# Idle products and a context rounded in halves at the start of a four-layer cross-attention kernel

## The chip, the core and the metric

The kernel runs on one core of one Trainium2 chip (trn2). The metric is device time in microseconds. Each time is that of one execution; the median of three is given with its extremes. The profile is of one further execution, and its times are counted from the first instruction of the program.

The engines go by these names: PE is TensorE's matrix product, PEld its loading of the stationary operand, DVE is VectorE, ACT ScalarE, POOL GpSimd, SP SyncE.

## The reference

Four cross-attention layers follow one another on `x` (4 batches, 512 positions, 128 channels). Every layer attends to the same context `ctx` (4 batches, 77 keys, 256 channels) with 16 heads. Layers 0, 2 and 3 have heads of 64:

```python
q = x @ Wq; k = ctx @ Wk; v = ctx @ Wv                  # heads of 64
logits = einsum('bhqd,bhkd->bhqk', q, k) * 64 ** -0.5
logits = logits + col_bias        # -20 * (1 - mask) in the columns of the marked keys
out = einsum('bhqk,bhkd->bhqd', softmax(logits), v)     # joined to 1024 channels
x = out @ Wo + bo + x
```

Layer 1 normalises `x` by its root mean square first, has heads of 8, four of which share keys and values, and no bias:

```python
q = rmsnorm(x, norm_w) @ wq; k = ctx @ wk; v = ctx @ wv
x = x + softmax(q @ k.T * 8 ** -0.5) @ v @ wo
```

The marked keys (`token_indices_A`, `token_indices_B`) are inputs, so the kernel works out where they lie at run time.

## The kernel before

**Precision.** A product of the three big layers is done in three passes of a faster kind: each operand is split into an upper half (rounded, `hi`) and a lower one (`lo`, the difference), and hi·hi, hi·lo and lo·hi are added up in PSUM. ScalarE writes the upper half with a copy that rounds, and VectorE or GpSimd subtracts for the lower one. This goes for the weights (`w_hi`, `w_lo`), the context (`ctx_hi`, `ctx_lo`), the keys (`kT_hi`, `kT_lo`), the product m of keys and query weights (`m_hi`, `m_lo`), and `x`.

**Steps.** Each engine goes through a list of steps written out in a string (`TENSOR_ORDER`, `SCALAR_ORDER`, `VECTOR_ORDER`, `GPSIMD_ORDER`). A step is a name, a layer and a number: `k0.2` is the third pair of key products of layer 0, `m0.0` the first product of keys with query weights, `scores0.5` the scores of query tile 5 (128 positions by 16 x 77 keys), `shift` the bias, maximum and subtraction of such a tile on VectorE, `exp` ScalarE's exponential, `sum` the denominators on VectorE and, in GpSimd's list, the scaling by them, `turn` the transposes of the probabilities, `vw` the values times the output weights, `others` and `turned` their remaining keys, `out` the parts of an output product, `newx` the split of the new `x`, and `rows` transposes of `x` for the last layer. `split2.wk0` is the split of one piece of layer 2's weights. The strings alone set the order on each engine; waits come from semaphores that the code counts from the strings. SyncE loads weight pieces into a ring of five slots, each when the product that used the slot before is done. Accumulators of most steps rotate through three pairs of PSUM banks, and through two from the first scores on.

**The opening.** VectorE zeroes a tile and loads the indices of the marked keys. TensorE does one *idle product*, whose result nothing reads (`keep_warm`, L431, 128 by 512 columns in full fp32, which is two instructions), then two rank products of one column (L455, L456), from which VectorE makes the matrix `order` that puts marked keys first (L853 to L856). Behind the ranks stands another idle product. Eight transposes with `order` (L472) lay the context into two PSUM banks, one for each half of the 256 channels (KC = 2). A third idle product and the marks' product (L462) follow, then the first context product `k0.0` (L482): two outputs of six passes, three for each half of the channels. It waits for the whole lower half of the context:

```python
if p == 0:
    pe.wait_ge(s_dve, BY_DVE["ctx", 0, 0, 0])
```

ScalarE rounds the context in one instruction over both banks (L717), VectorE subtracts in one (L891). After four k and eight m products (L510) come the first scores (L607). The bias of the marked keys (L871 to L880) is made on VectorE before that.

Of the kernel before, what the change touches and what calls it, by code (L numbers as in the profile page):

```python
# [5 lines left out]
F32 = mybir.dt.float32  # L6
# [105 lines left out]
ctx0.0 marks0.0 k0.0 k0.1 m0.0 k0.2 k0.3 m0.1 m0.2 m0.3 m0.4 m0.5 m0.6 m0.7 v0.0 scores0.0 v0.1 scores0.1 v0.2 v0.3  # L112
scores0.2 vw0.0 vw0.1 scores0.3 vw0.2 others0.0 vw0.3 scores0.4 turn0.0 turn0.1 turn0.2 turn0.3 scores0.5 turned0.0
k1.0 turn0.4 turn0.5 scores0.6 turn0.6 turn0.7 v1.0 out0.0 scores0.7 out0.1 out0.2 turn0.8 turn0.9 scores0.8 out0.3
out0.4 out0.5 scores0.9 turn0.10 out0.6 turn0.11 turn0.12 scores0.10 turn0.13 turn0.14 turn0.15 out0.7 vw1.0
scores0.11 turn0.16 turn0.17 out0.8 out0.9 newx0.0 scores0.12 out0.10 out0.11 turn0.18 turn0.19 scores0.13 out0.12
out0.13 out0.14 turn0.20 scores0.14 turn0.21 turn0.22 turn0.23 out0.15 turn0.24 scores0.15 sums1.0 out0.16 out0.17
turn0.25 out0.18 scores1.0 turn0.26 out0.19 newx0.1 scores1.1 turn0.27 out0.20 turn0.28 out0.21 out0.22 scores1.2
turn0.29 sums1.1 out0.23 turn0.30 scores1.3 turn0.31 turn1.0 turn1.1 out0.24 out0.25 scores1.4 out0.26 out0.27 out0.28
scores1.5 turn1.2 turn1.3 out0.29 turn1.4 turn1.5 scores1.6 out0.30 out0.31 turn1.6 scores1.7 turn1.7 newx0.2 turn1.8  # L120
sums1.2 turn1.9 scores1.8 o1.0 o1.1 turn1.10 turn1.11 scores1.9 o1.2 turn1.12 proj1.0 newx0.3 scores1.10 turn1.13
turn1.14 vw1.1 vw1.2 vw1.3 scores1.11 turn1.15 turn1.16 turn1.17 o1.3 o1.4 scores1.12 sums1.3 k2.0 turn1.18 scores1.13
o1.5 turn1.19 turn1.20 proj1.1 turn1.21 scores1.14 turn1.22 k2.1 k2.2 scores1.15 turn1.23 k2.3 m2.0 o1.6 m2.1 m2.2
m2.3 m2.4 o1.7 m2.5 m2.6 o1.8 m2.7 v2.0 turn1.24 scores2.0 turn1.25 v2.1 turn1.26 turn1.27 scores2.1 v2.2 v2.3
scores2.2 turn1.28 turn1.29 proj1.2 turn1.30 scores2.3 turn1.31 turn2.0 o1.9 o1.10 o1.11 scores2.4 turn2.1 turn2.2
vw2.0 vw2.1 scores2.5 turn2.3 turn2.4 vw2.2 proj1.3 scores2.6 turn2.5 turn2.6 others2.0 vw2.3 turn2.7 scores2.7
turn2.8 out2.0 out2.1 out2.2 scores2.8 turn2.9 turn2.10 out2.3 turn2.11 turned2.0 scores2.9 out2.4 out2.5 out2.6
turn2.12 scores2.10 turn2.13 turn2.14 turn2.15 out2.7 turn2.16 scores2.11 k3.0 k3.1 scores2.12 out2.8 turn2.17 out2.9
turn2.18 out2.10 scores2.13 out2.11 turn2.19 out2.12 turn2.20 scores2.14 turn2.21 out2.13 k3.2 k3.3 scores2.15
turn2.22 turn2.23 out2.14 out2.15 m3.0 m3.1 out2.16 out2.17 out2.18 m3.2 m3.3 out2.19 m3.4 m3.5 out2.20 out2.21 m3.6  # L130
m3.7 out2.22 out2.23 turn2.24 scores3.0 turn2.25 turn2.26 v3.0 turn2.27 scores3.1 turn2.28 v3.1 v3.2 turn2.29
scores3.2 v3.3 turn2.30 others3.0 turn2.31 scores3.3 rows3.0 out2.24 vw3.0 vw3.1 scores3.4 turn3.0 out2.25 turn3.1
out2.26 turn3.2 scores3.5 turn3.3 out2.27 out2.28 out2.29 scores3.6 out2.30 turn3.4 turn3.5 out2.31 scores3.7 turn3.6
turn3.7 out3.0 turned3.0 turn3.8 scores3.8 turn3.9 out3.1 vw3.2 vw3.3 scores3.9 turn3.10 turn3.11 out3.2 out3.3
scores3.10 turn3.12 out3.4 turn3.13 out3.5 out3.6 out3.7 scores3.11 turn3.14 turn3.15 out3.8 turn3.16 turn3.17
# [12 lines left out]
turn0.25 turn0.26 newx0.1 exp1.0 turn0.27 turn0.28 turn0.29 exp1.1 sums1.1 split2.wq0 turn0.30 turn0.31 turn1.0 exp1.2
exp1.3 turn1.1 exp1.4 turn1.2 turn1.3 turn1.4 turn1.5 exp1.5 turn1.6 exp1.6 turn1.7 newx0.2 turn1.8 turn1.9 sums1.2
exp1.7 exp1.8 turn1.10 turn1.11 o1.2 turn1.12 newx0.3 exp1.9 turn1.13 turn1.14 vw1.1 vw1.2 vw1.3 newx1.0 turn1.15  # L150
exp1.10 turn1.16 exp1.11 turn1.17 sums1.3 k2.0 exp1.12 turn1.18 o1.5 turn1.19 turn1.20 turn1.21 turn1.22 exp1.13 k2.1
k2.2 turn1.23 split2.wq1 k2.3 m2.0 split2.wv0 split2.wv1 m2.1 m2.2 split2.wv2 m2.3 m2.4 m2.5 m2.6 m2.7 exp1.14 v2.0
split2.wv3 turn1.24 turn1.25 exp1.15 v2.1 turn1.26 split3.wk0 turn1.27 o1.8 exp2.0 v2.2 v2.3 exp2.1 turn1.28 turn1.29
newx1.1 turn1.30 turn1.31 split3.wk1 turn2.0 exp2.2 newx1.2 exp2.3 split3.wk2 turn2.1 turn2.2 vw2.0 vw2.1 exp2.4
turn2.3 turn2.4 o1.11 vw2.2 exp2.5 turn2.5 turn2.6 others2.0 vw2.3 exp2.6 turn2.7 newx1.3 turn2.8 turn2.9 turn2.10
exp2.7 split3.wk3 exp2.8 split3.wq0 turned2.0 turn2.11 turn2.12 turn2.13 turn2.14 exp2.9 exp2.10 turn2.15 turn2.16
k3.0 k3.1 turn2.17 exp2.11 turn2.18 turn2.19 exp2.12 turn2.20 newx2.0 exp2.13 turn2.21 k3.2 k3.3 turn2.22 turn2.23
split3.wq1 split3.wv0 split3.wv1 m3.0 m3.1 exp2.14 exp2.15 m3.2 newx2.1 m3.3 m3.4 m3.5 m3.6 m3.7 split3.wv2 turn2.24
turn2.25 turn2.26 turn2.27 v3.0 exp3.0 turn2.28 v3.1 split3.wv3 v3.2 exp3.1 turn2.29 v3.3 turn2.30 turn2.31 others3.0
# [20 lines left out]
"""  # L180
GPSIMD_ORDER = """
# [59 lines left out]
def build(nc, x, ctx, w, vectors, idx, ranks, out):  # L241
    with ExitStack() as stack:
# [874 lines left out]
```

## Time and profile before

| | |
|---|---|
| median of 3 executions | 412.25 us (411.67 to 413.46) |
| the profiled execution | 411.71 us |
| its span, first to last instruction | 409.8 us |
| busy PE / DVE / ACT / POOL | 399.5 / 351.0 / 248.1 / 218.1 us |
| PE matmul instructions | 2828 |

The span is 1.9 us shorter than the execution that it belongs to. A busy share is a mean over stages with different limits. TensorE's matmuls overlap one another at their ends, so a row of consecutive matmuls is read by its starts or by the chain of waits, which counts no time twice; the chain's pieces are merged, `x24` being 24 instructions.

### The profile page before, as it was taken

To read this page: it belongs to the slowest core of one execution; us is meant where nothing else is said; L and a number is where in the kernel's file an instruction comes from. 1 tells how busy PE (TensorE), PEld (TensorE's weight loads), DVE (VectorE), ACT (ScalarE), POOL (GpSimd) and SP (SyncE) were. 2 spreads that over 40 slices of the span, in tenths; PEclk is the share of its full clock that TensorE was granted. 3 is DMA by queue.
4 is the path that set the end of the run, shared out by engine and by line. 5 is a ranking of instruction groups with operands and counts; after the bars stand their busy time and mean duration, and the time that the engine had idled before them with its cause. 6 is when DMAs were issued, how large, how long until landed. Compare 5 with 4: busy or idle time off the path is not lost.

```text
span 409.8 us, 7095 instructions
## 1 busy us (share of the span) xinstructions
PE 399.5 (97%) x2828; PEld 304.1 (74%) x2828; DVE 351.0 (86%) x450; ACT 248.1 (61%) x401; POOL 218.1 (53%) x177
## 2 busy tenths in 40 slices
PE   8989999999999999998999999999999999999997
PEld 4878876767555656674886877877589769999997
DVE  5869999999989999997899999999578997999650
ACT  4756683655455568657769766555655745753352
POOL 1633499544846464646567528445635642654440
DMA  8331110000000000021210010101110000000000
GB/s 273 118 91 41 54 51 2 0 2 1 2 0 0 2 0 2 26 53 53 77 53 2 2 52 2 51 2 52 50 28 2 0 2 2 14 13 14 26 14 27
DMA packets 8680, 12.85 MB, mean 31 GB/s; under 512 B 942, under 2 KB 3451, under 8 KB 8648
## 3 DMA queue, kind: packets, MB, share of 16 engines
q1 hardware_dynamic: 8472, 12.02, 9.7%
q8 instruction: 23, 0.38, 0.4%
q10 hardware_dynamic: 176, 0.39, 0.3%
q14 instruction: 9, 0.07, 0.1%
HBM read 11.35 MB, written 1.05 MB: 30 GB/s over the span
## 4 chain that ended last, share of the span: by engine, by line
PE 88%; DVE 7%; ACT 3%; issue 1%; DMA 1%; DVEq 0%
PE ps L607 20%; PE ps L658 16%; PE ps L618 15%; PE ps L482 10%; PE ps L678 9%; PE ps L586 4%; PE ps L510 3%; DVE mx L918 2%; DVE prob L928 2%; PE ps L562 2%; PE ps L636 2%; ACT pT L776 2%; PE ps L528 1%; DVE tot L935 1%; PE ps L643 1%; PE ps L431 1%
## 5 line engine op out<-in xcount | busy, mean ns | idle before, releaser
L928 DVE TENSOR_TENSOR prob<-ps,mx 128x539 f32<-128x539 f32 (+1 forms) x128 | 96.3, 795 | 6.4
L918 DVE TENSOR_REDUCE mx<-ps 128x16 f32<-128x1232 f32 x64 | 92.0, 1438 | 3.0 <-PE ps L586 1.2
L776 ACT COPY pT<-ps 128x512 f32<-128x512 f32 x128 | 68.7, 591 | 38.8 <-PE ps L618 37.9
L1045 POOL TENSOR_TENSOR prob<-prob,rec 128x1024 f32<-128x1024 f32 x48 | 91.7, 1911 | 0.0
L935 DVE TENSOR_REDUCE tot<-prob 128x16 f32<-128x1232 f32 x64 | 91.1, 1424 | 0.1
L792 ACT ACTIVATE prob<-prob 128x1232 f32<-128x1232 f32 x48 | 59.2, 1240 | 31.4 <-DVE prob L928 31.2
L658 PE MATMUL ps<-pT,vw 128*128 128x512 f32 (+1 forms) x160 | 76.2, 598 | 0.0
L618 PEld LDWEIGHTS ps<-vectors_sb,prob 128*128 128x128 f32 (+1 forms) x544 | 60.6, 140 | 17.8 <-issue 14.7
L618 PE MATMUL ps<-vectors_sb,prob 128*128 128x128 f32 (+1 forms) x544 | 71.4, 274 | 0.9 <-ACT pT L776 0.6
L1043 POOL TENSOR_TENSOR rest<-prob,rec 128x208 f32<-128x208 f32 x48 | 26.5, 551 | 85.4 <-DVE rec L937 84.0
L970 POOL TENSOR_TENSOR w_lo<-w_sb,w_hi 128x512 fp32r<-128x512 f32 (+1 forms) x28 | 35.0, 1258 | 44.9 <-ACT w_hi L712 34.7
L607 PE MATMUL ps<-m_hi,xT_hi 128*128 128x512 f32 x144 | 57.1, 396 | 1.8 <-DVE prob L928 1.8
L1029 POOL TENSOR_TENSOR prob<-prob,rec 128x1232 f32<-128x1232 f32 x16 | 36.0, 2250 | 31.3 <-DVE rec L937 31.2
L607 PE MATMUL ps<-m_hi,xT_lo 128*128 128x512 f32 x144 | 51.2, 355 | 0.0
L607 PE MATMUL ps<-m_lo,xT_hi 128*128 128x512 f32 x144 | 51.1, 355 | 0.0
L782 ACT COPY pT<-ps 104x256 f32<-104x256 f32 x64 | 24.0, 376 | 32.0 <-PE ps L618 32.0
L658 PEld LDWEIGHTS ps<-pT,vw 128*128 128x128 f32 (+1 forms) x160 | 27.3, 191 | 21.0 <-issue 20.8
L678 PE MATMUL ps<-vw,pT 128*128 128x128 f32 (+1 forms) x320 | 38.4, 275 | 0.0
L678 PEld LDWEIGHTS ps<-vw,pT 128*128 128x128 f32 (+1 forms) x320 | 37.0, 192 | 0.0
L607 PEld LDWEIGHTS ps<-m_hi,xT_hi 128*128 128x128 f32 x144 | 27.1, 188 | 12.1 <-DVE prob L928 5.1
L482 PE MATMUL ps<-ctx_hi,w_hi 128*128 128x308 f32 x100 | 32.1, 321 | 0.5 <-ACT pT L776 0.5
L607 PEld LDWEIGHTS ps<-m_lo,xT_hi 128*128 128x128 f32 x144 | 27.2, 189 | 5.7 <-issue 1.6
(113 smaller groups left out, 573.0 us busy)
## 6 DMA issues: line engine op xcount, KB each, us to landing
w_sb<-in_w SPq DMA_DIRECT2D x36, 256.0 KB, 2.6
xT<-in_x SPq DMA_DIRECT2D x4, 256.0 KB, 5.5
out_x<-out_sb SPq DMA_DIRECT2D x7, 128.0 KB, 1.8
ctx_sb<-in_ctx ACTq DMA_DIRECT2D x1, 308.0 KB
w_sb<-in_w SPq DMA_DIRECT2D x2, 128.0 KB, 2.1
vectors_sb<-in_vectors SPq DMA_DIRECT2D x1, 205.5 KB, 4.8
out_x<-out_sb SPq DMA_DIRECT2D x2, 64.0 KB, 1.5
pT<-in_ranks ACTq DMA_DIRECT2D x1, 70.1 KB
```

What stands on the lines that cost most here:

```text
L482: mm = nc.tensor.matmul(ps[:, bank + u, 0:BK], part, context, start=(n == 0), stop=(n == len(passes) - 1))
L607: mm = nc.tensor.matmul(ps[:, bank, 0:n], x_, m_[:, at:at + n], start=(step == 0), stop=(step == 2))
L618: mm = nc.tensor.transpose(ps[0:rows, bank + c // 4, c % 4 * P:(c % 4 + 1) * P], source[:, at:at + rows], ident_sb)
L658: mm = nc.tensor.matmul(ps[:, OUT_BANK], vw[0:rows, b, c], pT[0:rows, b % 2, c], start=(c == 0), stop=(c == NCHUNK - 1))
L678: mm = nc.tensor.matmul(ps[:, out_bank(l, g), (t - first) * C:(t - first + 1) * C], pT[0:rows, b % 2, c, j * P:(j + 1) * P], vw[0:rows, b, c],
L776: last = nc.scalar.copy(to[:, 4 * i:4 * i + 4], ps[:, bank + i].rearrange("p (c n) -> p c n", n=P))
L792: nc.scalar.activation(prob[:, t % RING], prob[:, t % RING], ACT.Exp, scale=scale).then_inc(s_exp, 1)
L918: nc.vector.tensor_reduce(mx[:, t % RING], by_heads, AX.X, ALU.max).then_inc(s_max, 1)
L928: nc.vector.tensor_tensor(by_head(prob[:, t % RING])[:, heads], by_heads[:, heads], mx[:, t % RING, heads].unsqueeze(2).to_broadcast([P, n ...
L935: nc.vector.tensor_reduce(tot[:, t % RING], by_head(prob[:, t % RING]), AX.X, ALU.add).then_inc(s_sum, 1)
L1029: nc.gpsimd.tensor_tensor(by_head(prob[:, t % RING]), by_head(prob[:, t % RING]), rec[:, t % RING].unsqueeze(2).to_broadcast([P, HEADS, KE ...
L1045: nc.gpsimd.tensor_tensor(middle, middle, by_two.to_broadcast([P, PAIRS, 2, HALF]), ALU.mult).then_inc(s_prob, 1)
```

## The change

Five things change in the code.

- `keep_warm` takes widths. Ahead of the rank products stand two idle products of 512 columns in place of one, behind them one as before, and behind the transposes one of 128 columns in place of 512.
- The context is rounded in two instructions of 308 columns on ScalarE and subtracted in two on VectorE, each for one half of the channels. The first of each counts on a semaphore of its own (`s_half_hi`, `s_half_lo`).
- Passes of every context product go hi·hi, lo·hi, hi·lo (weights first) in place of hi·hi, hi·lo, lo·hi.
- In the first output of `k0.0` the passes 0, 2, 3 and 5 each wait for the half that they read; before, all waited for the last one.
- The four order strings are written anew. They hold the same steps.

The code, without the strings:

```diff
@@ -346,6 +346,7 @@
         order = sb("order", [KEYS, KEYS])
 
         s_idx, s_const, s_ctx, s_x = sem("s_idx"), sem("s_const"), sem("s_ctx"), sem("s_x")
+        s_half_hi, s_half_lo = sem("s_half_hi"), sem("s_half_lo")
         s_load = [sem(f"s_load{i}") for i in range(WRING)]
         s_stored = sem("s_stored")
         s_zero, s_half, s_setup = sem("s_zero"), sem("s_half"), sem("s_setup")
@@ -426,9 +427,9 @@
 
         @block.tensor
         def _(pe):
-            def keep_warm(n):
-                for _ in range(n):
-                    nc.tensor.matmul(ps[:, OUT_BANK], xsq[:, 0:P], xsq, start=True, stop=True)
+            def keep_warm(*columns):
+                for n in columns:
+                    nc.tensor.matmul(ps[:, OUT_BANK, 0:n], xsq[:, 0:P], xsq[:, 0:n], start=True, stop=True)
 
             def take(step, l, n, i=0):
 
@@ -449,12 +450,12 @@
                     pe.wait_ge(s_wlo, len([p for p in SPLIT[:SPLIT.index(piece) + 1] if p not in SPLIT_BY_VECTOR]))
 
             pe.wait_ge(s_zero, 1)
-            keep_warm(1)
+            keep_warm(512, 512)
             pe.wait_ge(s_idx, 32)
             pe.wait_ge(s_marked, 1)
             nc.tensor.matmul(ps[0:KEYS, SETUP_BANK, 0:1], before_sb, marked, start=True, stop=True)
             nc.tensor.matmul(ps[0:KEYS, SETUP_BANK, 1:2], upto_sb, marked, start=True, stop=True).then_inc(s_cum_mm, 1)
-            keep_warm(1)
+            keep_warm(512)
 
             def marks(l, _):
                 pe.wait_ge(s_sides, 1)
@@ -471,24 +472,35 @@
                         at = place(b) * KEYS
                         mm = nc.tensor.transpose(ps[:, bank + kc, at:at + KEYS], ctx_sb[:, b, kc * P:(kc + 1) * P], order[:])
                     mm.then_inc(s_full, 1)
-                keep_warm(1)
-
-            def context_product(bank, l, name, p, u):
+                keep_warm(128)
+
+            def wait_context(n):
+
+                if n == 0:
+                    pe.wait_ge(s_half_hi, 1)
+                elif n == 2:
+                    pe.wait_ge(s_half_lo, 1)
+                elif n == 3:
+                    pe.wait_ge(s_act, BY_ACT["ctx", 0, 0, 0])
+                elif n == 5:
+                    pe.wait_ge(s_dve, BY_DVE["ctx", 0, 0, 0])
+
+            def context_product(bank, l, name, p, u, first=False):
                 hi, lo = halves(w_hi, l, name, p), halves(w_lo, l, name, p)
                 at = slice(u * P, (u + 1) * P)
                 passes = [(part[:, kc, at], context[:, kc])
-                          for kc in range(KC) for part, context in ((hi, ctx_hi), (hi, ctx_lo), (lo, ctx_hi))]
+                          for kc in range(KC) for part, context in ((hi, ctx_hi), (lo, ctx_hi), (hi, ctx_lo))]
                 for n, (part, context) in enumerate(passes):
+                    if first:
+                        wait_context(n)
                     mm = nc.tensor.matmul(ps[:, bank + u, 0:BK], part, context, start=(n == 0), stop=(n == len(passes) - 1))
                 mm.then_inc(s_full, 1)
 
             def k(l, p):
                 bank = take("k", l, p)
                 wait_split(l, "wk", p)
-                if p == 0:
-                    pe.wait_ge(s_dve, BY_DVE["ctx", 0, 0, 0])
                 for u in range(1 if l == NORMED else 2):
-                    context_product(bank, l, "wk", p, u)
+                    context_product(bank, l, "wk", p, u, first=(l == 0 and p == 0 and u == 0))
 
             def v(l, p):
                 bank = take("v", l, p)
@@ -713,8 +725,9 @@
 
             def turn_ctx(l, _):
                 bank = slot_banks("ctx", l, 0)
-                act.wait_ge(s_full, FULL["ctx", l, 0, 0])
-                nc.scalar.copy(ctx_hi[:], ps[:, bank:bank + 2, 0:BK]).then_inc(s_act, 1)
+                for kc in range(KC):
+                    act.wait_ge(s_full, FULL["ctx", l, 0, 0] - 1 + kc)
+                    nc.scalar.copy(ctx_hi[:, kc], ps[:, bank + kc, 0:BK]).then_inc(s_half_hi if kc == 0 else s_act, 1)
 
             def k(l, p):
                 bank = slot_banks("k", l, p)
@@ -887,9 +900,13 @@
 
             def turn_ctx(l, _):
                 bank = slot_banks("ctx", l, 0)
-                dve.wait_ge(s_act, BY_ACT["ctx", l, 0, 0])
-                nc.vector.tensor_tensor(ctx_lo[:], ps[:, bank:bank + 2, 0:BK], ctx_hi[:].bitcast(F32), ALU.subtract
-                                        ).then_inc(s_dve, 1)
+                for kc in range(KC):
+                    if kc == 0:
+                        dve.wait_ge(s_half_hi, 1)
+                    else:
+                        dve.wait_ge(s_act, BY_ACT["ctx", l, 0, 0])
+                    nc.vector.tensor_tensor(ctx_lo[:, kc], ps[:, bank + kc, 0:BK], ctx_hi[:, kc].bitcast(F32), ALU.subtract
+                                            ).then_inc(s_half_lo if kc == 0 else s_dve, 1)
 
             def k(l, p):
                 bank = slot_banks("k", l, p)
```

A line of the tables reads like this (VectorE):

```diff
-split0.wk0 sides0.0 ctx0.0 split0.wk1 split0.wk2 split0.wk3 k0.0 marks0.0 k0.1 m0.0 k0.2 k0.3 m0.1 m0.2 m0.3 m0.4 m0.5
+split0.wk0 sides0.0 ctx0.0 split0.wk1 split0.wk2 split0.wk3 marks0.0 k0.0 k0.1 k0.2 m0.0 k0.3 m0.1 m0.2 m0.3 m0.4 m0.5
```

TensorE's instructions of the opening, before (L431 the idle products, L455 and L456 the ranks, L472 the transposes, L462 the marks, L482 passes of `k0.0`, in brackets the semaphores waited for):

```order
L431 MATMUL ps<-values_or_spare 128x512 [waits s_zero]
L455 MATMUL ps<-pT 77x1 [waits s_marked,s_idx]
L456 MATMUL ps<-pT 77x1
L431 MATMUL ps<-values_or_spare 128x512
L472 MATMUL ps<-order,ctx_sb 128x77 [waits s_ctx,s_order]
L472 MATMUL ps<-order,ctx_sb 128x77 x7
L431 MATMUL ps<-values_or_spare 128x512
L462 MATMUL ps<-pT 128x96 [waits s_half,s_sides]
L482 MATMUL ps<-ctx_hi,w_hi 128x308 [waits s_dve,s_wlo_dve]
L482 MATMUL ps<-ctx_lo,w_hi 128x308
L482 MATMUL ps<-ctx_hi,w_lo 128x308
```

and in the changed kernel (L432, L456 and L457, L473, L463, L496):

```order
L432 MATMUL ps<-values_or_spare 128x512 [waits s_zero]
L432 MATMUL ps<-values_or_spare 128x512
L456 MATMUL ps<-pT 77x1 [waits s_marked,s_idx]
L457 MATMUL ps<-pT 77x1
L432 MATMUL ps<-values_or_spare 128x512
L473 MATMUL ps<-order,ctx_sb 128x77 [waits s_ctx,s_order]
L473 MATMUL ps<-order,ctx_sb 128x77 x7
L432 MATMUL ps<-values_or_spare 128x128
L463 MATMUL ps<-pT 128x96 [waits s_half,s_sides]
L496 MATMUL ps<-ctx_hi,w_hi 128x308 [waits s_half_hi,s_wlo_dve]
L496 MATMUL ps<-ctx_hi,w_lo 128x308
L496 MATMUL ps<-ctx_lo,w_hi 128x308 [waits s_half_lo]
```

A second wide product stands before the ranks, a narrow one before the marks, and the passes wait one by one.

ScalarE's instructions of the opening, before (L712 rounds a weight piece, L717 the context, L725 copies a k, L796 rounds a piece of `x`, L742 copies an m):

```order
L712 CAST w_hi<-w_sb 128x512 [waits s_load1]
L717 CAST ctx_hi<-ps 128x616 [waits s_full]
L712 CAST w_hi<-w_sb 128x512 [waits s_load2]
L712 CAST w_hi<-w_sb 128x512 [waits s_load3]
L712 CAST w_hi<-w_sb 128x512 [waits s_load4]
L725 CAST kT_hi<-ps 128x616 [waits s_full]
L796 CAST xT_hi<-xT 128x512 [waits s_x] x3
L725 CAST kT_hi<-ps 128x616 [waits s_full]
L742 CAST m_hi<-ps 128x2x4x77 [waits s_full]
L712 CAST w_hi<-w_sb 128x512 [waits s_load0]
L712 CAST w_hi<-w_sb 128x512 [waits s_load1]
L725 CAST kT_hi<-ps 128x616 [waits s_full] x2
```

and in the changed kernel (L724, L730, L738, L809, L755):

```order
L730 CAST ctx_hi<-ps 128x308 [waits s_full] x2
L724 CAST w_hi<-w_sb 128x512 [waits s_load1]
L724 CAST w_hi<-w_sb 128x512 [waits s_load2]
L724 CAST w_hi<-w_sb 128x512 [waits s_load3]
L738 CAST kT_hi<-ps 128x616 [waits s_full]
L724 CAST w_hi<-w_sb 128x512 [waits s_load4]
L738 CAST kT_hi<-ps 128x616 [waits s_full]
L809 CAST xT_hi<-xT 128x512 [waits s_x] x2
L724 CAST w_hi<-w_sb 128x512 [waits s_load0]
L809 CAST xT_hi<-xT 128x512 [waits s_x]
L738 CAST kT_hi<-ps 128x616 [waits s_full]
L755 CAST m_hi<-ps 128x2x4x77 [waits s_full]
```

The second weight piece is now rounded behind the context. A weight piece and a piece of `x` stand ahead of the copy of the third k, the first m and a weight piece ahead of that of the fourth.

ScalarE around the turned values of layer 0, before (L756 copies the turned values, L776 and L782 the transposed probabilities, L792 is the exponential, L723 copies the keys of layer 1; the two L712 round pieces of layer 2's weights):

```order
L792 ACTIVATE prob<-prob 128x1232 [waits s_shift]
L796 CAST xT_hi<-xT 128x512 [waits s_x]
L776 COPY pT<-ps 128x4x128 [waits s_full] x2
L782 COPY pT<-ps 104x2x128 [waits s_full]
L712 CAST w_hi<-w_sb 128x512 [waits s_load4]
L712 CAST w_hi<-w_sb 128x512 [waits s_load0]
L756 COPY vw<-ps 104x4x256 [waits s_full]
L723 COPY values_or_spare<-ps 128x308 [waits s_full]
L792 ACTIVATE prob<-prob 128x1232 [waits s_shift]
```

and in the changed kernel (L769, L789, L795, L805, L736):

```order
L805 ACTIVATE prob<-prob 128x1232 [waits s_shift]
L789 COPY pT<-ps 128x4x128 [waits s_full] x2
L795 COPY pT<-ps 104x2x128 [waits s_full]
L805 ACTIVATE prob<-prob 128x1232 [waits s_shift]
L769 COPY vw<-ps 104x4x256 [waits s_full]
L736 COPY values_or_spare<-ps 128x308 [waits s_full]
```

The two casts and one of `x` no longer stand there.

## Rows read from the trace of the kernel before

**Rows 1.** The page: busy time and instructions by engine; the chain by engine.

```profile
PE 399.5 (97%) x2828; PEld 304.1 (74%) x2828; DVE 351.0 (86%) x450; ACT 248.1 (61%) x401; POOL 218.1 (53%) x177
...
PE 88%; DVE 7%; ACT 3%; issue 1%; DMA 1%; DVEq 0%
```

**Rows 2.** Stretches: from:to, length, busy (count) of PE, PEld, DVE, ACT, POOL, PEclk, DMA, GB/s.

```profile
0.00:9.31 9.31, 7.50 (x20) 3.74 (x21) 4.46 (x19) 4.31 (x7) 0.87 (x8) 1.00 0.78 260
...
24.30:60.00 35.70, 32.49 (x324) 27.85 (x322) 30.70 (x38) 23.93 (x37) 19.93 (x18) 1.00 0.16 49
```

**Rows 3.** The chain of waits, 0 to 40: start, length, engine, line.

```profile
3.89 0.39 PE ps L455 x2
...
4.54 1.92 PE ps L431 x2
6.45 1.03 PE ps L472 x8
7.48 1.79 PE ps L431 x2
...
24.46 1.73 PE ps L607 x9
```

**Rows 4.** The chain of waits, 24 to 75.

```profile
51.41 1.04 ACT w_hi L712 x2
...
53.61 1.28 PE ps L618 x10
...
63.66 1.09 PE ps L618 x10
...
66.75 3.44 PE ps L658 x8
```

**Rows 5.** Timeline, PE in the opening: start, length, engine, line, operands, count, idle before.

```profile
1.44 2.08 PE L431 MATMUL ps<-values_or_spare 128*128 128x512 f32 x2 [1.44 <-DVE values_or_spare L839]
...
9.31 0.39 PE L482 MATMUL ps<-ctx_hi,w_hi 128*128 128x308 f32 x1
...
9.54 0.30 PE L482 MATMUL ps<-ctx_lo,w_hi 128*128 128x308 f32 x1
...
11.10 0.30 PE L482 MATMUL ps<-ctx_hi,w_hi 128*128 128x308 f32 x1
```

**Rows 6.** Timeline, DVE and ACT in the opening.

```profile
5.15 0.26 DVE L856 TENSOR_SCALAR order<-pT 77x77 f32<-77x77 f32 x1
...
7.52 0.67 ACT L717 CAST ctx_hi<-ps 128x616 fp32r<-128x616 f32 x1 [0.56 <-PE ps L472]
...
8.29 0.80 DVE L891 TENSOR_TENSOR ctx_lo<-ps,ctx_hi 128x616 fp32r<-128x616 f32 x1 [1.26 <-ACT ctx_hi L717]
...
12.72 0.25 DVE L871 COPY in_place<-ps 128x96 f32<-128x96 f32 x1
...
13.67 0.36 DVE L880 TENSOR_TENSOR bias<-bias,rest 128x192 f32<-128x192 f32 x1
...
17.20 0.67 ACT L725 CAST kT_hi<-ps 128x616 fp32r<-128x616 f32 x1 [0.40 <-PE ps L482]
...
18.63 5.44 DVE L905 TENSOR_TENSOR m_lo<-ps,m_hi 128x616 fp32r<-128x616 f32 x7
```

**Rows 7.** Timeline, two narrower operations from PSUM (DVE, ACT).

```profile
26.21 0.37 DVE L915 TENSOR_TENSOR ps<-ps,bias 128x192 f32<-128x192 f32 x1 [2.14 <-PE ps L607]
...
53.37 0.42 ACT L723 COPY values_or_spare<-ps 128x308 f32<-128x308 f32 x1
```

**Rows 8.** Tile w_lo, 0 to 30: count, duration in ns min/median/max, starts.

```profile
L970 POOL TENSOR_TENSOR w_lo<-w_sb,w_hi x6: 1288/1294/1604, 9.8 to 26.3; 128x512 fp32r<-128x512 f32 x6
L885 DVE TENSOR_TENSOR w_lo<-w_sb,w_hi x4: 681/688/1778, 5.5 to 10.2; 128x512 fp32r<-128x512 f32 x4
```

**Rows 9.** Waits of PE: instruction, awaited one, total us, times, longest.

```profile
PE ps L618 <- ACT pT L776: 0.6, 1, 0.6
PE ps L482 <- ACT pT L776: 0.5, 1, 0.5
```

More of the change, by code:

```diff
@@ new lines @@
+out2.8 out2.9 out2.10 scores2.13 out2.11 out2.12 turn2.19 turn2.20 out2.13 turn2.21 scores2.14 k3.2 k3.3 scores2.15
+out2.14 turn2.22 turn2.23 out2.15 m3.0 m3.1 out2.16 out2.17 turn2.24 out2.18 m3.2 m3.3 out2.19 m3.4 m3.5 out2.20
+out2.21 m3.6 m3.7 out2.22 out2.23 scores3.0 turn2.25 turn2.26 v3.0 turn2.27 scores3.1 v3.1 v3.2 turn2.28 scores3.2
+turn2.29 turn2.30 v3.3 rows3.0 scores3.3 turn2.31 turn3.0 out2.24 out2.25 turn3.1 rows3.1 scores3.4 vw3.0 others3.0
+vw3.1 scores3.5 turn3.2 turn3.3 out2.26 out2.27 scores3.6 out2.28 turn3.4 turn3.5 out2.29 out2.30 out2.31 turned3.0
@@ new lines @@
+scores3.7 turn3.6 turn3.7 out3.0 out3.1 turn3.8 scores3.8 turn3.9 turn3.10 vw3.2 vw3.3 scores3.9 turn3.11 out3.2
+out3.3 turn3.12 turn3.13 scores3.10 out3.4 out3.5 out3.6 out3.7 scores3.11 turn3.14 turn3.15 out3.8 turn3.16 turn3.17
+scores3.12 out3.9 out3.10 out3.11 scores3.13 turn3.18 turn3.19 out3.12 out3.13 out3.14 scores3.14 rows3.2 rows3.3
+out3.15 turn3.20 out3.16 turn3.21 out3.17 out3.18 out3.19 scores3.15 turn3.22 out3.20 turn3.23 turn3.24 turn3.25
+out3.21 out3.22 out3.23 turn3.26 turn3.27 out3.24 out3.25 out3.26 turn3.28 out3.27 turn3.29 turn3.30 out3.28 turn3.31
@@ new lines @@
+turn1.3 turn1.4 exp1.4 vw1.1 exp1.5 turn1.5 turn1.6 exp1.6 turn1.7 newx0.2 sums1.2 turn1.8 exp1.7 turn1.9 turn1.10
+split2.wq0 exp1.8 o1.2 turn1.11 turn1.12 vw1.2 exp1.9 turn1.13 newx0.3 turn1.14 vw1.3 exp1.10 turn1.15 turn1.16
+turn1.17 exp1.11 sums1.3 turn1.18 newx1.0 k2.0 exp1.12 o1.5 turn1.19 turn1.20 turn1.21 newx1.1 turn1.22 exp1.13 k2.1
+k2.2 exp1.14 turn1.23 split2.wq1 split2.wv0 split2.wv1 m2.0 k2.3 m2.1 m2.2 m2.3 m2.4 m2.5 m2.6 m2.7 split2.wv2 v2.0
+o1.8 turn1.24 turn1.25 exp1.15 v2.1 turn1.26 turn1.27 split2.wv3 split3.wk0 v2.2 exp2.0 v2.3 exp2.1 turn1.28
@@ new lines @@
+turn2.26 turn2.27 split3.wv3 v3.0 exp3.0 v3.1 newx2.2 v3.2 turn2.28 exp3.1 turn2.29 turn2.30 v3.3 rows3.0 turn2.31
+turn3.0 exp3.2 turn3.1 rows3.1 exp3.3 vw3.0 others3.0 vw3.1 turn3.2 exp3.4 exp3.5 turn3.3 turn3.4 turn3.5 turned3.0
+turn3.6 turn3.7 exp3.6 turn3.8 turn3.9 turn3.10 exp3.7 newx2.3 vw3.2 vw3.3 turn3.11 exp3.8 exp3.9 turn3.12 turn3.13
+turn3.14 turn3.15 turn3.16 turn3.17 exp3.10 exp3.11 turn3.18 exp3.12 turn3.19 exp3.13 rows3.2 rows3.3 turn3.20 exp3.14
+turn3.21 turn3.22 turn3.23 exp3.15 turn3.24 turn3.25 turn3.26 turn3.27 turn3.28 turn3.29 turn3.30 turn3.31
@@ new lines @@
+shift0.13 sum0.12 shift0.14 residual0.1 sum0.13 shift0.15 sum0.14 shift1.0 sum0.15 shift1.1 sum1.0 shift1.2 sum1.1
+residual0.2 shift1.3 sum1.2 shift1.4 sum1.3 shift1.5 sum1.4 shift1.6 sum1.5 residual0.3 shift1.7 sum1.6 shift1.8
+sum1.7 shift1.9 sum1.8 residual1.0 shift1.10 sum1.9 shift1.11 sum1.10 shift1.12 sum1.11 k2.0 shift1.13 residual1.1
+sum1.12 shift1.14 k2.1 k2.2 shift1.15 m2.0 k2.3 m2.1 m2.2 m2.3 m2.4 m2.5 m2.6 m2.7 sum1.13 sum1.14 shift2.0 sum1.15
+shift2.1 sum2.0 shift2.2 residual1.2 sum2.1 shift2.3 sum2.2 shift2.4 sum2.3 shift2.5 residual1.3 sum2.4 shift2.6
```

109 lines of the change are left out of this document (42 added, 67 removed).

## The prediction

> **What bounds the kernel now.** Start at the page of the profile: TensorE is busy for 97% of the span, and the chain that ended last runs through it for 88% [rows 1]. That leaves two sorts of places where time can be won: where TensorE idles, and where it runs slowly. The table by stretch shows the first: 7.50 us busy of the first 9.31, and 32.49 of the 35.70 us between 24.3 and 60, so 1.8 and 3.2 us idle [rows 2]. Its column of granted clock reads 1.00 everywhere, the full 2.4 GHz, but the durations of the opening say otherwise. An idle product of 512 columns takes 1.79 us in the chain [rows 3], while eight TensorE instructions of the same width take 3.44 us at 66.75 [rows 4]; two of them make one product, so 0.86 us. The pace of the opening is therefore that of the lower level, 1.2 GHz. In the first context product the step from one pass to the next is 0.23 us (9.31 to 9.54), and over the next eleven it is 1.56 / 11 = 0.14 us [rows 5]: the full pace comes at about 9.5 us, after TensorE has worked without a break since the second idle product.
>
> The chain of the opening [rows 3] reads: rank products at 3.89, idle product at 4.54, transposes of the context at 6.45, another idle product of 1.79 us at 7.48, and the first context product behind the marks at about 9.5. VectorE finishes the context's lower half at 8.29 + 0.80 = 9.09 [rows 6], so the idle product and that half end almost together.
>
> **The change part by part.**
> *Two idle products ahead of the ranks.* The first product runs from 1.44 for 2.08 us [rows 5]; a second behind it takes about 1.79 [rows 3], so the pair ends at 5.31. Today the rank products wait for VectorE and start at 3.89; they would start at some 5.1 (an instruction here starts up to 0.2 before its predecessor ends) and end at 5.75 instead of 4.54, 1.2 us later. The order matrix follows, 5.15 + 0.26 = 5.41 now [rows 6], 6.6 then. What the second product buys is unbroken work from 1.44 on.
> *If the pace doubles by 6 to 7 us.* The third idle product ends at some 6.7. The transposes need the order matrix and their weights, so they start at about 7.25. Ten transposes of 128 columns take 1.09 us at full pace, at 63.66 [rows 4]; eight of 77 columns are then 8 x 0.11 x 77 / 128 = 0.53 us instead of 1.03 [rows 3]. Their first half is full at about 7.75, the second at 8.0.
> *Rounding in halves.* ScalarE's copy of 616 columns takes 0.67 [rows 6]; a copy of 308 columns stands in the trace at 0.42 [rows 7]. Upper halves: 8.2 and 8.6. VectorE has no row of 308 columns; 192 from PSUM take 0.37 [rows 7], 616 take 0.80 [rows 6], so half lies between 0.37 and 0.80, and by the line between them at 0.49. Lower halves: 8.7 and 9.15. The added cost of two instructions against one is 0.17 on ScalarE and 0.18 on VectorE.
> *Passes as halves arrive.* The idle product of 128 columns takes a quarter of a long one (0.2 to 0.45), the marks as now, so the first pass starts at about 8.3; the third waits for 8.7, the sixth for 9.15, and six more follow at 0.14. The second context product then starts at 10.15 against 11.10 [rows 5]: 0.95 us earlier.
> *What stands behind it.* The four bias operations of VectorE (12.72 up to 13.67 + 0.36, 1.31 us) move ahead of the first key half [rows 6], and so the first product m moves behind the third k. ScalarE's casts of weight pieces take 0.52 each (two in 1.04 at 51.41 [rows 4]); three of the first four now stand behind the context's copies (8.6 to 10.2), each still ahead of the k that needs it. Further on two casts (a weight piece, x) stand directly ahead of the third k's copy, and the copy of the first m and another weight cast ahead of the fourth k's, which is at 17.20 now [rows 6]. Going down that queue by these durations, with the third and fourth k taken at 11.85 and 14.2, that copy starts at about 16.6: of the 0.95 us 0.35 is lost. VectorE then runs its last seven m halves (5.44 us from 18.63) without a gap [rows 6], and the first scores, done at 24.46 + 1.73 now [rows 3], come 0.6 us earlier. One thing bounds this from both sides: the w_lo subtraction on VectorE takes 0.68 us, but 1.78 in the one case in which GpSimd's ran beside it, and GpSimd's 1.60 instead of 1.29 [rows 8]. After the change GpSimd's first piece starts at some 11.6 and would meet the bias operations instead: a cost of 0 to 1.1, partly covered, since TensorE has the third k to do. So 0 to 1.1 us for the opening; I take 0.6, nearest to the queue as worked out.
> *The plan behind the opening.* The same steps in another order; no work goes. The one place where the chain shows the gain is at 51.41: two casts of layer 2's weights (1.04 us) ahead of the copy of the turned values, for which TensorE waits until 53.61 [rows 4]. They move behind the ninth exponential and further. The transposes that the copy needs end only at about 52.3, so 0.15 of the 1.04 is freed. Elsewhere the moves are of one or two output parts across a score step; TensorE's work between two scores changes by 0.4 to 0.9 us back and forth and sums to the same, and where TensorE never idles that costs nothing. Its bounds are the ACT waits that the first tiles show, 0.6 and 0.5 us [rows 9], gained or doubled: 1.1 either way. I take 0.15.
> *Sum.* -0.6 - 0.15 = -0.75 against the profiled execution, 411.71 us, so 410.96. The median of the runs shown is 412.25, 0.54 above it, which gives 411.5.
>
> **Where a rule bears on it.** The row says that the full pace came at 9.5 in this execution [rows 5]. The Trainium skill, page "TensorE: Matmul & The Clock Gate", section "Part 1: The HAM clock gate", says that the clock's monitor is not aligned with the kernel's start, so the moment of the rise moves from run to run. By that rule the opening's gain would come in some executions and be missing in others, which is the first rival; no row of one execution can show it.
>
> **The rivals.**
> *1. The pace doubles no earlier than now.* Then the third idle product ends at 7.6, the transposes take their 1.03 us, the halves come at 8.65, 9.2 and 9.7, and the first pass starts at about 9.35, half-paced once: the second k at 11.1, as now. The queue changes still cost about 0.35, the casts give 0.15: 412.25 + 0.2 = 412.45. For it: the rise came only after 5 us of unbroken work. Against it: that work starts 3 us earlier after the change.
> *2. Slower: the pace doubles later than now.* The idle product before the first pass shrinks from 512 to 128 columns, and the passes now wait up to four times, so TensorE pauses at 8.3 to 9.2 where it now works through. If that holds the lower level over both first context products, 24 passes cost 0.23 to 0.26 instead of 0.14, some 0.115 each [rows 5]: 24 x 0.115 = 2.8 us, and 412.25 + 2.8 + 0.2 = 415.2. It decides from about eight slow passes on, where the loss passes the gain of 0.95. Against it: two whole products of work before.
> *3. The plan gives more.* Of the 3.2 us of idle TensorE between 24.3 and 60 [rows 2] ScalarE's copies account for about 1.1 [rows 9]; with these gone and the opening at 0.95, 412.25 - 0.95 - 1.1 - 0.15 = 410.05. For it: the layer 2 casts leave just that stretch. Against it: the waits on VectorE there depend on the chain from score to maximum to score, which nothing shortens.
>
> **How the numbers follow.** Forecast 0.50, rival 1 0.20, rival 2 0.12, rival 3 0.18. The forecast's own range is 410.4 to 412.3 (opening 1.1 to 0, the plan around it). A measurement here can tell about 0.5%, 2.06 us, so the bounds are 410.2 and 414.3. Faster: rival 3 for two thirds (0.12) and the forecast's lower edge (0.08), 0.20. Slower: rival 2, 0.12. Same: 0.68. The range leaves out about half of rival 3 and rival 2 above its half: 409.8 to 413.8.
>
> **What would show it.** In the chain of the profile after: rank products about 1.2 us later (near 5.1); the transposes at some 0.07 us apiece, and passes at 0.14 from the first on (pace doubled early), else rival 1 or, if the second k steps at 0.25 too, rival 2. The second k near 10.2 and the first scores from about 23.7 on. No w_hi cast between 48 and 53. Wrong would be a first pass after 9.3, third-k copies on ScalarE so late that the first scores start no earlier than 24.3, or new waits of TensorE beyond a us between 24 and 60.

## The result and the profile after

The changed kernel takes 410.88 us (median of 10 executions, 409.91 to 411.26); the kernel before, on the same chip, 412.16 (10 executions). The ratio is 0.996, 95% interval 0.9945 to 0.9975. That is 1.28 us (0.3%) between the medians and 0.4% by the ratio, in the direction and within the range that were forecast. The sum had 0.75. Two further comparisons of the same pair gave 0.9957 (0.9943 to 0.9970) and 0.9966 (0.9952 to 0.9981).

The profiled execution took 410.20 us against 411.71 of the one before. The page, as in [rows 1]:

```profile
span 408.3 us, 7101 instructions
...
PE 398.1 (97%) x2830; PEld 303.4 (74%) x2830; DVE 349.8 (86%) x451; ACT 249.3 (61%) x402; POOL 218.0 (53%) x177
...
PE 88%; DVE 8%; ACT 3%; issue 1%; DVEq 0%
```

TensorE's share and the chain's are what they were. By stretch (columns as in [rows 2], cut at the first pass and the first scores of this kernel):

```profile
0.00:7.58 7.58, 6.14 (x22) 3.03 (x23) 3.54 (x18) 2.62 (x5) 0.47 (x7) 1.00 0.67 218
...
22.82:58.50 35.68, 32.45 (x323) 27.88 (x322) 30.66 (x38) 23.00 (x35) 24.07 (x21) 1.00 0.17 49
```

Before the first pass TensorE now idles 1.44 us, and that pass starts at 7.58 instead of 9.31. Between the first scores and 35.7 us later it idles 3.23 us; 3.21 it was. Nothing was won there. The chain of the opening, to be read beside [rows 3]:

```profile
1.44 3.75 PE ps L432 x4
5.19 0.07 PE ps L456 x2
5.26 0.14 PE ps L457 x2
5.40 0.97 PE ps L432 x2
6.37 0.72 PE ps L473 x8
7.09 0.27 PE ps L432 x2
...
7.80 3.56 PE ps L496 x24
...
11.39 0.68 ACT kT_hi L738
12.06 1.03 ACT xT_hi L809 x2
...
22.98 1.72 PE ps L619 x9
```

The rank products stand at 5.19 instead of 3.89, but take 0.21 us instead of 0.65: the pace has already doubled. The third idle product costs 0.97, the eight transposes 0.72, and the product that took 1.79 is down to 0.27. The timeline, beside [rows 5, 6] (L869 makes `order`, L730 rounds, L908 subtracts, L738 copies the fourth k, L922 the m halves):

```profile
6.02 0.26 DVE L869 TENSOR_SCALAR order<-pT 77x77 f32<-77x77 f32 x1
...
6.86 0.73 ACT L730 CAST ctx_hi<-ps 128x308 fp32r<-128x308 f32 x2 [0.53 <-PE ps L473]
...
7.40 0.86 DVE L908 TENSOR_TENSOR ctx_lo<-ps,ctx_hi 128x308 fp32r<-128x308 f32 x2
...
7.58 0.39 PE L496 MATMUL ps<-ctx_hi,w_hi 128*128 128x308 f32 x1
...
7.81 0.30 PE L496 MATMUL ps<-ctx_hi,w_lo 128*128 128x308 f32 x1
...
7.95 0.40 PE L496 MATMUL ps<-ctx_lo,w_hi 128*128 128x308 f32 x1
...
8.18 0.31 PE L496 MATMUL ps<-ctx_hi,w_hi 128*128 128x308 f32 x1
...
9.47 0.30 PE L496 MATMUL ps<-ctx_hi,w_hi 128*128 128x308 f32 x1
...
15.68 0.69 ACT L738 CAST kT_hi<-ps 128x616 fp32r<-128x616 f32 x1
...
17.12 5.43 DVE L922 TENSOR_TENSOR m_lo<-ps,m_hi 128x616 fp32r<-128x616 f32 x7
```

The order matrix is done at 6.28, 0.87 later than before, and the first transpose starts 0.05 behind it. The third pass takes 0.40 us where its neighbours take 0.30, and the fourth starts 0.23 behind it instead of 0.14: the third waited for its lower half, the first of VectorE's two, done at 7.9. The first step, 0.23, is that of [rows 5]. The second k starts at 9.47 (11.10 before), the fourth k's copy at 15.68 (17.20), the run of seven m halves at 17.12 (18.63), the scores at 22.82 (24.30, the row of [rows 3] less the overlap).

From there the lead is carried. First scores of layers 1, 2 and 3, in the kernel before:

```profile
107.27 0.47 PE L586 MATMUL ps<-m_second,queries 64*128 64x104 f32 x3
...
197.61 0.48 PE L607 MATMUL ps<-m_hi,xT_hi 128*128 128x512 f32 x1
...
298.56 0.48 PE L607 MATMUL ps<-m_hi,xT_hi 128*128 128x512 f32 x1
```

and in the changed one:

```profile
105.58 0.92 PE L598 MATMUL ps<-m_second,queries 64*128 64x104 f32 x5
...
196.12 0.48 PE L619 MATMUL ps<-m_hi,xT_hi 128*128 128x512 f32 x1
...
296.67 0.80 PE L619 MATMUL ps<-m_hi,xT_hi 128*128 128x512 f32 x1
```

They are 1.69, 1.49 and 1.89 us earlier, and the end is 1.5 us earlier (spans 409.8 and 408.3). Other scores start between 3.4 us earlier and 0.1 later, as output parts stand on the other side of them, and come back. So the whole change of the profiled execution is the 1.48 us of its opening. The same holds for every run below: from the first scores to the end of the span 385.4 to 385.8 us pass in all 14 profiles, with either set of strings.

### The profile page after: what moved, and what is told of

It reads as the page before. It is cut to its first block, busy times and chain, and to the rows that moved or that the text cites. A ratio compares the mean times of both kernels' runs of the same rounds, so it can differ in the third digit from the quotient of the medians.

```text
span 408.3 us, 7101 instructions
## 1 busy us (share of the span) xinstructions
PE 398.1 (97%) x2830; PEld 303.4 (74%) x2830; DVE 349.8 (86%) x451; ACT 249.3 (61%) x402; POOL 218.0 (53%) x177
## 4 chain that ended last, share of the span: by engine, by line
PE 88%; DVE 8%; ACT 3%; issue 1%; DVEq 0%
PE ps L619 20%; PE ps L670 16%; PE ps L630 16%; PE ps L690 9%; PE ps L496 8%; PE ps L598 4%; PE ps L574 3%; PE ps L522 3%; DVE mx L935 2%; DVE prob L945 2%; PE ps L648 2%; PE ps L540 1%; DVE tot L952 1%; PE ps L432 1%; ACT pT L789 1%; PE ps L655 1%
## 5 line engine op out<-in xcount | busy, mean ns | idle before, releaser
L789 ACT COPY pT<-ps 128x512 f32<-128x512 f32 x128 | 68.8, 590 | 44.5 <-PE ps L630 43.3
L805 ACT ACTIVATE prob<-prob 128x1232 f32<-128x1232 f32 x48 | 59.5, 1242 | 16.7 <-DVE prob L945 16.7
L795 ACT COPY pT<-ps 104x256 f32<-104x256 f32 x64 | 24.0, 375 | 34.9 <-PE ps L630 34.7
L619 PEld LDWEIGHTS ps<-m_hi,xT_hi 128*128 128x128 f32 x144 | 27.1, 188 | 12.9 <-DVE prob L945 6.0
L496 PE MATMUL ps<-ctx_hi,w_hi 128*128 128x308 f32 x100 | 31.6, 316 | 0.5 <-ACT pT L789 0.5
```

The costliest lines, as they stand in the source:

```text
L496: mm = nc.tensor.matmul(ps[:, bank + u, 0:BK], part, context, start=(n == 0), stop=(n == len(passes) - 1))
L619: mm = nc.tensor.matmul(ps[:, bank, 0:n], x_, m_[:, at:at + n], start=(step == 0), stop=(step == 2))
L789: last = nc.scalar.copy(to[:, 4 * i:4 * i + 4], ps[:, bank + i].rearrange("p (c n) -> p c n", n=P))
L805: nc.scalar.activation(prob[:, t % RING], prob[:, t % RING], ACT.Exp, scale=scale).then_inc(s_exp, 1)
```

## The experiments

Three ideas were to be told apart. Theory A: the opening gains by the early pace and the halves, and the rewritten strings are neutral. Rivals: the strings carry it (B), or the halves alone do (C). The ratios are to the kernel before of the same series, with 95% intervals; "first scores" is the start in the profiled execution (24.30 before, 22.82 after). The expectations name times in microseconds; in the series of the first four runs the kernel before took 411.67, half a microsecond less than the 412.16 above, so there the ratio decides and not the time.

**One part undone or done alone.**

The idle products of before:

```diff
-            keep_warm(512, 512)
+            keep_warm(512)
...
-                keep_warm(128)
+                keep_warm(512)
```

> The changed kernel with the idle products of before (one of 512 columns ahead of the ranks, one behind, one of 512 behind the transposes); halves, waits by pass and strings stay. Theory A (the earlier full pace is what gains, and halves only count if TensorE is free for them): the third idle product holds TensorE until about 9.3 again, the first scores start near 24.3, and the time is 412.0 to 412.5. Theory B (the strings gain): about 411.2 or less. Theory C (the halves gain by themselves): the second k starts 0.3 to 0.9 us before 11.1, 411.3 to 411.9.

Measured: 411.67 against 411.67 of before, ratio 0.9995 (0.9983 to 1.0008); first scores 23.97. In its chain the third idle product ends late although the pace doubles while it runs:

```profile
6.42 1.03 PE ps L473 x8
7.45 1.41 PE ps L432 x2
...
9.05 3.46 PE ps L496 x24
```

Without the new idle products the gain is gone, as A said. A's time and its first scores near 24.3 missed; the time and the second k, at 10.62, lie within what C named. But the ratio leaves C no gain in the median, and the second k of this one execution is early because the pace doubled within the third idle product, which took 1.79 in the profile of before.

The context in one piece (ScalarE's and VectorE's loops over `kc` replaced by the single instructions of before):

```diff
                 wait_split(l, "wk", p)
+                if p == 0:
+                    pe.wait_ge(s_dve, BY_DVE["ctx", 0, 0, 0])
...
-                    context_product(bank, l, "wk", p, u, first=(l == 0 and p == 0 and u == 0))
+                    context_product(bank, l, "wk", p, u, first=False)
```

> The changed kernel with the context rounded in one instruction on ScalarE and subtracted in one on VectorE, and the first product waiting for both halves; idle products and strings stay. Theory A: upper half 7.1 to 7.8, lower half to 8.6, first pass at 8.65, second k at about 10.3 instead of 9.5: 0.8 us of the gain goes, 411.5 to 411.9. Rival C (halves carry nearly all of it): 412.1 or more. Rival B (strings): 410.7 to 411.1.

Measured: 411.71 against 411.67, 0.9998 (0.9987 to 1.0008); first scores 24.25, second k at 10.88. Its chain:

```profile
6.80 0.55 PE ps L473 x8
...
7.37 0.68 ACT ctx_hi L731
...
8.15 0.81 DVE ctx_lo L905
...
9.10 3.68 PE ps L496 x24
```

The pace doubles early (0.55 for the transposes), and yet the first pass waits until 9.10 behind 0.68 + 0.81 us of rounding. In microseconds that is A's range; by the ratio the loss is all of the gain, more than A's 0.8 and what C said, but C's reason, that the halves carry the gain, falls by the run before: in the medians neither the new idle products nor the halves bring anything without the other.

The strings of before in the changed code (ScalarE's first line; the other strings likewise):

```diff
-split0.wk0 ctx0.0 split0.wk1 split0.wk2 split0.wk3 k0.0 split0.wq0 k0.1 x0.0 x0.1 split0.wq1 x0.2 k0.2 m0.0 split0.wv0
+split0.wk0 split0.wk1 ctx0.0 split0.wk2 split0.wk3 split0.wq0 k0.0 x0.0 x0.1 x0.2 k0.1 m0.0 split0.wq1 split0.wv0 k0.2
```

> The changed kernel's code with the four order strings of before. Theory A: the first scores start at about 23 to 23.3 (the old order has one weight cast ahead of the context and the biases behind the first k) and the shift stays to the end: 410.9 to 411.3. Rival B (the strings carry 0.5 us or more): 411.5 or more.

Measured: 411.53, 0.9993 (0.9981 to 1.0006); second k at 9.39, earlier even than in the changed kernel, but first scores only at 23.75. So A's "strings are neutral" is wrong: something between the second k and the scores gave 0.9 us back. And the strings alone, in the code of before:

> The code of before with the four new order strings, so only the order of steps changes. Theory A: first scores within 0.4 us of 24.3, time 412.0 to 412.6. Rival B: 411.6 or less.

Measured: 411.45 against 411.67, 0.9995 (0.9986 to 1.0003); first scores 24.23. The time is within B's 411.6, but by the ratio the strings alone give nothing, so B falls too. The profile shows why an early pace is of no use without the halves: TensorE's opening is that of before, yet here the third idle product took 1.48 us in the timeline instead of 2.00, as the pace doubled within it. The first pass then waited 0.29 us for the context's lower half and started at 9.15, only 0.16 earlier. So with any one of the three parts undone the gain was gone. The idle products alone and the halves alone were not run.

**What the strings are needed for.** One line of ScalarE's string, changed in the changed kernel:

```diff
-k0.0 split0.wq0 k0.1 x0.0 x0.1 split0.wq1 x0.2 k0.2 m0.0
+k0.0 split0.wq0 x0.0 x0.1 x0.2 k0.1 split0.wq1 k0.2 m0.0
```

> The changed kernel unaltered, on the chip and beside the runs of before that the other three of this call have. Theory A (the opening): first scores 1.0 to 1.5 us earlier than before and 410.2 to 411.0 against 411.7 of before. Rival (the first comparison was the chip's doing): within 0.4 us of before.

> The changed kernel with one edit in ScalarE's string: the casts x0.0, x0.1 and x0.2 ahead of the copy k0.1, as in the order of before, instead of behind it. Theory A2 (the transfer of x lands at about 11.5 whatever the opening does, and ScalarE waits for it in order): x casts from 11.5 to 13.15, the second k's copy at 13.2 instead of 11.4, first scores near 23.7, 0.8 to 1.0 us slower than the unaltered kernel. Rival (other parts of the strings made the difference): within 0.3 us of it.

Measured in one series: unaltered 410.51 (first scores 23.00, 1.30 earlier than before, as A had it), with the three casts first 411.21 (23.94; 0.70 slower where A2 had 0.8 to 1.0), before 412.14; ratios 0.9957 and 0.9973 (0.9960 to 0.9986). The chain of the latter:

```profile
5.86 5.82 DMA xT<-in_x
...
11.70 1.66 ACT xT_hi L809 x3
13.36 0.58 ACT kT_hi L738
```

ScalarE takes its steps in order. The casts of `x` wait for a transfer that lands at 11.7 here and at 11.5 in the run with all strings of before, and the second k's copy, which the unaltered kernel makes at 11.6, waits behind them until 13.4. Before the change the second k ended at about 12.9, after that landing, so the order of before cost 0.5 at most. This accounts for the 0.9 us of the first scores: 0.94 by this one edit, 0.93 by all the strings of before. In the medians the edit costs 0.70 us and keeps part of the gain, which the run with all strings of before did not; the two intervals overlap, and whether the strings do more than this is not shown.

**ScalarE's queue.** The same string with `x0.1` and `x0.2` behind the m copies (ahead of `v0.0` and behind `v0.1`, beyond what is shown; its two lines are joined here), `split0.wq1` behind the third k and `split0.wv0` between the fourth k and the second m:

```diff
-k0.0 split0.wq0 k0.1 x0.0 x0.1 split0.wq1 x0.2 k0.2 m0.0 split0.wv0 k0.3 m0.1 m0.2
+k0.0 split0.wq0 k0.1 x0.0 k0.2 split0.wq1 m0.0 k0.3 split0.wv0 m0.1 m0.2
```

> The changed kernel with ScalarE's casts x0.1 and x0.2 moved behind the m copies, and two weight casts each moved one copy later, so that the copies of the third and fourth k do not queue. Theory A3 (the queue of ScalarE now sets the first scores): first scores 0.2 to 0.6 us earlier, 0.2 to 0.6 us faster than the unaltered kernel. Rival (VectorE's own work sets it, since it must do four k and eight m halves): no change within 0.15.

Measured: 410.80 (0.9971, 0.9958 to 0.9985) against 410.51 unaltered; first pass as early (7.59 and 7.63), first scores 23.31 and 23.00. A miss. ScalarE's timeline shows the mistake:

```profile
15.79 0.67 ACT L738 CAST kT_hi<-ps 128x616 fp32r<-128x616 f32 x1 [0.74 <-PE ps L496]
16.36 0.62 ACT L724 CAST w_hi<-w_sb 128x512 fp32r<-128x512 f32 x1
16.88 1.90 ACT L755 CAST m_hi<-ps 128x616 fp32r<-128x616 f32 x3
```

The cast stands at 16.36 ahead of the second m's copy (L755), which is now at 16.88. Put behind the third m, and `split0.wq1` behind the first:

```diff
-k0.0 split0.wq0 k0.1 x0.0 x0.1 split0.wq1 x0.2 k0.2 m0.0 split0.wv0 k0.3 m0.1 m0.2
+k0.0 split0.wq0 k0.1 x0.0 k0.2 m0.0 split0.wq1 k0.3 m0.1 m0.2 split0.wv0
```

> The changed kernel with x0.1 and x0.2 behind the m copies, and the weight casts wq1 behind the first m and wv0 behind the third m, so that no cast stands ahead of the third k, the fourth k or the second m. Theory A3 (ScalarE's queue): m halves on VectorE start 0.1 to 0.3 us earlier, first scores the same amount earlier, 410.2 to 410.5. Rival (TensorE's end of the fourth k sets it): within 0.1 us of the unaltered kernel.

Measured: 410.51 (0.9960, 0.9946 to 0.9974) beside 410.80 for the unaltered kernel of the same series, first scores 23.62 and 23.60. The opening is no earlier: TensorE's end of the fourth k sets the m halves. The medians' 0.3 us lies inside both intervals; no better version is shown by it.

**How much idle work, and where.** First shorter products ahead of and behind the ranks:

```diff
-            keep_warm(512, 512)
+            keep_warm(512, 160)
...
-            keep_warm(512)
+            keep_warm(256)
```

> The changed kernel with idle products of 512 and 160 columns ahead of the ranks and 256 behind, instead of 512 and 512 and 512. Theory A4 (the ranks now wait 1.3 us for idle work, and the pace would have doubled anyway by the transposes): ranks at 3.9, order at 5.4, first pass near 6.8, first scores up to 0.8 us earlier: 0.4 to 0.8 faster than the unaltered kernel. Rival (the long idle products are what lets the pace double early): transposes at 0.13 us apiece and first pass near 7.6 or later at half pace, 0 to 1 us slower.

Measured: 411.62 against 412.14 (0.9984, 0.9969 to 1.0000), 1.1 us slower than the unaltered kernel of its series. The transposes start at 5.63, and half pace eats it:

```profile
5.63 1.26 PE ps L473 x8
...
7.78 5.00 PE ps L496 x24
```

24 passes took 5.00 us, 0.21 each. Then one product ahead and the rest unaltered:

```diff
-            keep_warm(512, 512)
+            keep_warm(512)
```

> The changed kernel with one idle product ahead of the ranks as before, but 128 columns behind the transposes, the halves and the new strings. Theory A (the second product ahead buys the early pace): the pace doubles during the first or second context product as in the run with the short second product, first scores 0.6 to 1.4 us later than in the unaltered kernel, time 411.1 to 411.8. Rival (the narrow product behind the transposes and the halves are enough, since ranks and order come 1 us earlier): first scores within 0.3 us of the unaltered kernel's, 410.4 to 410.9.

In the same series a wide product behind the transposes, and the kernel unaltered:

```diff
-                keep_warm(128)
+                keep_warm(512)
```

> The changed kernel with 512 columns instead of 128 behind the transposes. Theory A (the narrow product frees TensorE for the first passes): at full pace the product costs 0.65 us more, the first pass starts near 8.2 and the second k near 9.9 (the waits for halves are then hidden): first scores 0.2 to 0.6 us later, 410.7 to 411.2. Rival (the narrow product lets TensorE pause and the pace is held back, so the wide one is better): as fast as the unaltered kernel or faster.

> The changed kernel unaltered, for the differences of this call and one more execution of its opening. Theory A: 410.3 to 410.9, second k between 9.3 and 10.2, transposes at full pace. By the rule that the rise of the pace is not aligned with the kernel's start, one execution in several would show it later, with a second k near 11.

Measured in one series: one ahead 411.15 (0.9972, 0.9958 to 0.9987; first scores 24.06), wide product behind 410.78 (0.9969, 0.9955 to 0.9982; 23.93), unaltered 410.80 (first scores 23.60), before 411.68. The chain with one ahead:

```profile
6.39 1.03 PE ps L473 x8
...
8.31 4.29 PE ps L496 x24
```

The transposes run at half pace, and of the 24 passes the first seven do too: the step between passes falls from 0.26 to 0.14 us at about 10. The second product ahead is thus worth some 0.35 us in the medians and 0.46 in the first scores of that series; as the two intervals overlap, this is not shown clear of the noise. For the width behind the transposes nothing is settled: 0.33 us between the profiles, none between the medians.

What the second wide product does to the pace is clear over all the profiles. In the nine with two wide products ahead of the ranks the eight transposes took 0.70 to 0.75 us in the timeline; in the five others (before, `e1_old_idle`, `e4_plan_alone`, `e8_short_second`, `e9_one_ahead`) 1.23 to 1.26. So the early pace of the changed kernel was not the luck of one execution.

The unaltered kernel's third profile shows how much is left to chance:

```profile
5.22 0.14 PE ps L456 x2
5.35 0.26 PE ps L457 x2
5.61 1.75 PE ps L432 x2
7.36 0.54 PE ps L473 x8
...
8.36 3.77 PE ps L496 x24
```

It is the same program as in the chain after, but the third idle product takes 1.75 us where it took 0.97, and the transposes start 0.99 later. The second k is at 10.24, the execution at 410.89. In the second profile the same product takes 1.06, the second k is at 9.65, and the execution is at 410.34. So the moment at which the pace doubles moves by some 2 us between executions, and the time goes with it: 410.20, 410.34 and 410.89 for first scores at 22.82, 23.00 and 23.60.

## Why the prediction came out as it did

- *What bounds the kernel, and that a lead of the opening is kept*: held. 1.48 us at the first scores, 1.5 at the end. One reading was wrong: the step of 0.23 from 9.31 to 9.54 is no sign of the half pace. At full pace the first step of a context product is as long (13.52 to 13.77 in the trace of before); at half pace it is 0.40 (8.01 to 8.41 with one product ahead). So the pace had doubled by 9.3, not at 9.5. The sum does not hang on it.
- *Two idle products, ranks 1.2 us later*: held (5.01 in the timeline for 5.1, order 0.87 later for 1.2). The rank products themselves were taken at 0.65 us; at full pace they took 0.21.
- *Transposes at about 7.25*: the first step that failed in size. The prediction put some 0.65 us between the order matrix (6.6) and the first transpose without a row for it; in the trace of before that gap is filled by the idle product. Measured it is 0.05, and 0.21 in the run with the later casts of `x`. In the profiled execution the transposes start at 6.33.
- *Halves*: held. The two copies took 0.73 us and the two subtractions 0.86, each 0.06 more than the single instruction of before, where 0.17 and 0.18 were added; waits between passes came to 0.1 to 0.25 us in three profiles; the run with the context in one piece shows that without them the gain is nil.
- *0.35 us lost in ScalarE's queue*: mis-sized. Between the second k (1.63 earlier) and the first scores (1.48) 0.15 is lost, and 0.16 in the third profile (0.86 and 0.70). The bias operations moved ahead of the first key half took 0.25 to 0.36 us each and were nearly done when GpSimd's piece began at 11.01: the 1.1 for that clash was not paid.
- *The strings, 0.15 for the two casts, neutral otherwise*: this step failed. Between the sixth scores (1.46 earlier) and the seventh (1.67) about 0.2 was gained, also by the strings alone (0.07 and 0.27); it is gone by the end of layer 1 (1.49), so the term ended at nothing. No cast of weights stands between 48 and 53 any more, as forecast. What the step missed is a wait that the opening's lead would have run into: the landing of `x` at 11.5 to 11.7, and ScalarE's casts in front of the second k's copy. Their move is worth 0.7 us of time with the early opening; with the opening of before all the strings together gave nothing. The prediction counted ScalarE's moves as a queue cost only.
- *Sum*: the term of the opening, 0.6, measured 1.48, 1.30 and 0.70 in three profiled executions. Its own bounds, 0 to 1.1, were too narrow at the top. Of the 0.88 that the profiled execution has beyond the term, 0.68 lies ahead of the second k (1.63 earlier for 0.95), 0.20 in the queue. The range, 409.8 to 413.8, holds the time of the kernel before too; that the result lies in it says nothing of the steps.
- *Rival 1, no earlier pace*: seen in part. In the third execution the pace doubled about 2 us later than in the first, but even there before the transposes, and none of the three lost all. Here the rule of the Trainium skill ("TensorE: Matmul & The Clock Gate", section "Part 1: The HAM clock gate"), that the rise moves from run to run, agrees with the trace: third idle products of 0.97, 1.06 and 1.75 us in one program. The ±500 ns that the section gives for this shift is less than the 2 us found here.
- *Rival 2, a later pace*: did not occur in the changed kernel; it is what the shorter products brought. There a pass at half pace took 0.26 us against 0.14, so 0.12 more where the rival had 0.115.
- *Rival 3, more from the plan between 24 and 60*: fell, 3.23 us of idle TensorE against 3.21.

## What to carry to other kernels

When a stage is to start earlier, list what does not move with it, transfers above all, and look on every in-order engine for steps that wait for these ahead of steps that are to move. A part of a change can be worth nothing alone and yet cost the whole gain when it is taken out, so undo each part as well as doing it alone. An interval between two rows is a latency only if the second engine was free.

## What was not expected

The column of granted clock reads 1.00 in every stretch that was read, also where an idle product of 512 columns takes 1.75 us; the one that `e10_long_behind` has behind the transposes takes 0.90. So the steps between matmuls show the pace, not that column, and that the clock's lower level is what halves the pace is inferred from this factor of two. The executions of the kernel before spread from 411.4 to 413.9 us, those of the changed kernel from 409.9 to 411.7. That the spread comes from the moment at which the pace doubles fits the three profiles above, but was not shown for the kernel before, of which there is one profile. It is not all of it: the granted clock over a whole execution was 0.996 in 14 of the 16 executions of before above 413 us in the experiments, and in the slowest one of the unaltered kernel (411.66). Where the clock was lower in these, no profile shows.
